# Expert-sum steps in pairs, and a tail ring of twelve steps, in a four-batch two-layer kernel

## The edit

In the loop, two neighbouring steps that are both in `scan` form a group. Scaling, clamp, Exp, reciprocal and product are done once for the group's four experts. The dot products of the whole next group are done before its scaling, so they run up to two steps ahead; in steps outside `scan` both dot products and the scaling of the next step now come before both adds. The loop's ring keeps four steps. In `last_sum`, eight more steps of rows are put into buffers that are free by then, each step has one semaphore for both gathers, and the scaled values have tiles of their own. Semaphores of the stages are given back before it.

```diff
+    def part(self, t, j):
+        return t[:, j % 2, 0:EG * (self.start_of[j + 1] - self.start_of[j])]
     def dve(self, dve, steps):
         self.chain = self.m.dve_chain.on(dve)
         for n in range(self.dve_n, min(self.dve_n + steps, self.last)):
-            more = n + 1 < self.last
+            j = self.group_of[n]
+            after, more = self.start_of[j + 1], self.start_of[j + 1] < self.last
             if n == self.first:
-                for i in range(EG):
-                    self.dot(dve, n, i)
-                self.scale(dve, n)
-            if more:
-                self.dot(dve, n + 1, 0)
-            self.weight(dve, n)
+                self.dots(dve, after - 1)
+                self.scale(dve, 0)
+            if n == after - 1 and more:
+                self.dots(dve, self.start_of[j + 2] - 1)
+                self.scale(dve, j + 1)
+            elif more:
+                self.dots(dve, after)
+            if n == self.start_of[j]:
+                self.weight(dve, j)
             for i in range(EG):
-                if i and more:
-                    self.dot(dve, n + 1, i)
-                if i == EG - 1 and more:
-                    self.scale(dve, n + 1)
                 self.add(dve, n, i)
...
-def last_sum(nc, s, m, sem):
+def last_sum(nc, d, s, m, sem):
+    DEEP, FRESH = 12, s.first + EBUF
...
+    def rows(n):
+        if n >= FRESH and (n - FRESH) % DEEP < len(more):
+            return more[(n - FRESH) % DEEP]
+        return s.s.rows[:, n % EBUF, :, :]
...
         def _(pool):
-            for n in range(s.first, STEPS - EBUF):
-                pool.wait_ge(sem("t_add"), n - s.first + 1)
-                pool.wait_ge(sem("t_part"), n - s.first + 1)
-                s.gather(n + EBUF)
+            for n in range(FRESH, STEPS):
...
+                if n - DEEP >= s.first:
+                    pool.wait_ge(sem("t_add"), n - DEEP - s.first + 1)
+                    pool.wait_ge(sem("t_part"), n - DEEP - s.first + 1)
+                t, g = s.at(n)
+                for i in range(EG):
+                    nc.gpsimd.indirect_dma_start(
+                        out=rows(n)[:, i, :], out_offset=None, in_=d["experts"],
+                        in_offset=bass.IndirectOffsetOnAxis(ap=m.idx[:, t, g.start + i:g.start + i + 1], axis=0)
+                    ).then_inc(landed(n), 16)
...
+            def dots(n):
+                for i in range(EG):
+                    if n < FRESH:
+                        dve.wait_ge(sem(f"t_in{n % EBUF}{i}"), s.b * (16 * STEPS // EBUF) + 16 * (n // EBUF + 1))
+                    elif i == 0:
+                        dve.wait_ge(landed(n), 16 * EG * ((n - FRESH) // DEEP + 1))
```

More of the change, by code:

```diff
@@ L122, in program @@
         sems, made = {}, {}
-        first = ctx.enter_context(ExitStack())
+        first, stages = ctx.enter_context(ExitStack()), ctx.enter_context(ExitStack())
+        owner = [ctx]
         def sem(name):
             if name not in sems:
-                sems[name] = (first if name.startswith("q_") else ctx).enter_context(nc.semaphore(name))
+                stack = first if name.startswith("q_") else ctx if name.startswith("t_in") else owner[0]
+                sems[name] = stack.enter_context(nc.semaphore(name))
             return sems[name]
@@ L174, in program @@
         m.sum.rows = m.ring[:].rearrange("p (n i x) -> p n i x", n=EBUF, i=EG)
[L175 to L178, removed]
+        m.sum.z = sb("sum_z", [P, 2, 2 * EG])
+        m.sum.w = sb("sum_w", [P, 2, 2 * EG])
+        m.sum.zp = sb("sum_zp", [P, 2, 2 * EG])
+        m.sum.ez = sb("sum_ez", [P, 2, 2 * EG])
         m.sum.stat = sb("sum_stat", [P, 6])
@@ L188, in program @@
         once = set(sems)
+        owner[0] = stages
         def batch(b, beside, before):
@@ L208, in program @@
             batch(b, before, before)
-        last_sum(nc, ExpertSum(nc, d, BATCH - 1, out, m, sem, (), NEW_STEPS, STEPS, "t"), m, sem)
+        stages.close()
+        for name in [n for n in sems if n not in once and not n.startswith("t_in")]:
+            del sems[name]
+        owner[0] = ctx
+        last_sum(nc, d, ExpertSum(nc, d, BATCH - 1, out, m, sem, (), NEW_STEPS, STEPS, "t"), m, sem)
 def col(m, name, i):
@@ L1985, in __init__ @@
         self.nc, self.d, self.b, self.out, self.m, self.s, self.sem = nc, d, b, out, m, m.sum, sem
-        self.dve_n = self.act_n = self.pool_n = first
+        self.dve_n = self.act_n = self.pool_n = self.dotted = first
+        self.start_of, self.group_of = [], {}
+        n = first
+        while n < last:
+            self.start_of.append(n)
+            size = 2 if n in scan and n + 1 in scan and n + 1 < last else 1
+            for k in range(n, n + size):
+                self.group_of[k] = len(self.start_of) - 1
+            n += size
+        self.start_of.append(last)
         self.zp, self.done, self.z, self.added = (f"{tag}_{x}" for x in ("zp", "act", "z", "add"))
@@ L2023, in act @@
         for n in range(self.act_n, min(self.act_n + steps, self.last)):
-            act.wait_ge(self.sem(self.zp), n - self.first + 1)
+            j = self.group_of[n]
+            if n != self.start_of[j]:
+                continue
+            act.wait_ge(self.sem(self.zp), j + 1)
             if n in self.scan:
-                e = self.s.ez[:, n % 2, :]
+                e = self.part(self.s.ez, j)
                 self.act_chain.step(A(e, e, ACT.Exp, scale=-1.0))
@@ L2029, in act @@
             else:
-                ins = A(self.s.w[:, n % EBUF, :], self.s.zp[:, n % 2, :], ACT.Silu)
+                ins = A(self.part(self.s.w, j), self.part(self.s.zp, j), ACT.Silu)
             ins.then_inc(self.sem(self.done), 1)
@@ L2035, in dot @@
     def dot(self, dve, n, i):
-        t, g = self.at(n)
+        j = self.group_of[n]
         dve.wait_ge(self.sem(f"t_in{n % EBUF}{i}"), self.b * (16 * STEPS // EBUF) + 16 * (n // EBUF + 1))
-        down = self.s.rows[:, n % EBUF, i, 0:DP]
-        self.nc.vector.tensor_tensor_reduce(out=down, in0=down, in1=self.m.ht[:, t, :], scale=1.0, scalar=0.0, op0=ALU.mult,
-                                            op1=ALU.add, accum_out=self.s.z[:, n % EBUF, i:i + 1]).then_inc(self.sem(self.z), 1)
@@ L2043, in scale @@
[L2043 to L2047, removed]
+        down, at = self.s.rows[:, n % EBUF, i, 0:DP], (n - self.start_of[j]) * EG + i
+        self.nc.vector.tensor_tensor_reduce(out=down, in0=down, in1=self.m.ht[:, n // NEG, :], scale=1.0, scalar=0.0,
+                                            op0=ALU.mult, op1=ALU.add,
+                                            accum_out=self.s.z[:, j % 2, at:at + 1]).then_inc(self.sem(self.z), 1)
@@ new lines, in dots, with scale @@
+    def dots(self, dve, n):
+        for k in range(self.dotted, n + 1):
+            for i in range(EG):
+                self.dot(dve, k, i)
+        self.dotted = max(self.dotted, n + 1)
+    def scale(self, dve, j):
+        n, end = self.start_of[j], self.start_of[j + 1]
+        dve.wait_ge(self.sem(self.z), EG * (end - self.first))
+        V, zp, pr = self.nc.vector, self.part(self.s.zp, j), self.m.pr[:].rearrange("p t e -> p (t e)")
+        ins = V.tensor_tensor(zp, self.part(self.s.z, j), pr[:, EG * n:EG * end], ALU.mult)
@@ L2048, in scale, with weight @@
         if n in self.scan:
             self.chain.step(ins)
-            ins = V.tensor_scalar(self.s.ez[:, n % 2, :], zp, EXP_MIN, None, ALU.max)
+            ins = V.tensor_scalar(self.part(self.s.ez, j), zp, EXP_MIN, None, ALU.max)
         ins.then_inc(self.sem(self.zp), 1)
[L2053 to L2058, removed]
+    def weight(self, dve, j):
+        dve.wait_ge(self.sem(self.done), j + 1)
+        if self.start_of[j] in self.scan:
+            V, e = self.nc.vector, self.part(self.s.ez, j)
@@ L2059, in weight @@
             self.chain.step(V.reciprocal(e, e))
-            self.chain.step(V.tensor_tensor(self.s.w[:, n % EBUF, :], e, self.s.zp[:, n % 2, :], ALU.mult))
+            self.chain.step(V.tensor_tensor(self.part(self.s.w, j), e, self.part(self.s.zp, j), ALU.mult))
     def add(self, dve, n, i):
-        t, g = self.at(n)
-        x, k = self.m.xr[:, t, :], (n - self.first) * EG + i
+        j, k = self.group_of[n], (n - self.first) * EG + i
+        x, at = self.m.xr[:, n // NEG, :], (n - self.start_of[j]) * EG + i
@@ L2065, in add @@
         if k:
             dve.wait_ge(self.sem(self.added), k)
-        self.nc.vector.scalar_tensor_tensor(x, self.s.rows[:, n % EBUF, i, DP:], self.s.w[:, n % EBUF, i:i + 1], x,
+        self.nc.vector.scalar_tensor_tensor(x, self.s.rows[:, n % EBUF, i, DP:], self.s.w[:, j % 2, at:at + 1], x,
                                             ALU.mult, ALU.add).then_inc(self.sem(self.added), 1)
@@ L2114, in stored, with landed @@
         eng.wait_ge(self.sem("out_done"), NT * 16)
-def last_sum(nc, s, m, sem):
+def last_sum(nc, d, s, m, sem):
+    DEEP, FRESH = 12, s.first + EBUF
     diag = m.xT[:, 0, 0:2 * P].rearrange("p (n l) -> p n l", n=2)
```

(54 more changed lines are left out.)

## What the kernel has to compute

```python
de = down_embed[indices]                       # 256 wide
ue = up_embed[indices]                         # 512 wide
z = jnp.einsum('btd,bthkd->bthk', h, de)
z = silu(z * jax.nn.softmax(sc, axis=-1))
out = jnp.einsum('bthk,bthkd->btd', z, ue)
x = layernorm(x + out)
```

## The kernel as it stood

| | us |
|---|---|
| median of 3 runs (lowest, highest) | 4381.44 (4369.49, 4382.13) |
| the profiled execution | 4377.87 |
| its span | 4376.1 |
| busy TensorE, VectorE, ScalarE, GpSimd | 3600.0, 2805.3, 1461.0, 1516.4 |
| first matmul of `last_sum` | starts at 4033.9 |
| VectorE idle before dot products, for gathered rows | 177.7 |
| VectorE idle before reciprocals, for ScalarE | 50.5 |

### One profiled run, no edit

How to read it: one execution, slowest core, us unless ns; L and a number is a source line. 1 busy time by engine, 2 the same in 40 slices (tenths; PEclk the granted TensorE clock), 3 DMA queues, 4 the chain that set the end, 5 groups by cost and what they waited for, 6 DMA issues and landing times. The chain is left out here.

```text
span 4376.1 us, 84335 instructions
## 1 busy us (share of the span) xinstructions
PE 3600.0 (82%) x33462; PEld 2423.8 (55%) x33462; DVE 2805.3 (64%) x7569; ACT 1461.0 (33%) x3917; POOL 1516.4 (35%) x1460
## 2 busy tenths in 40 slices
PE   6779999888787889897778889987778789987676
PEld 3444487784443377794443368776444357876111
DVE  4652534266777767666768667756787676757665
ACT  3431433224431433233541333322542333322222
POOL 2101211013446433232437243321446353322776
PEclk9979989898888979898889878988989888988655
DMA  4121000143346423244437322343435532344887
GB/s 143 45 78 58 20 3 2 73 147 123 109 129 225 135 59 96 98 159 155 131 109 234 125 87 75 115 143 132 149 116 183 178 105 78 87 163 172 293 289 260
DMA packets 105894, 556.04 MB, mean 127 GB/s; under 512 B 19600, under 2 KB 19984, under 8 KB 97936
## 3 DMA queue, kind: packets, MB, share of 16 engines
q0 software_dynamic: 81920, 402.72, 29.5%
q1 hardware_dynamic: 20976, 143.08, 8.6%
q10 hardware_dynamic: 2592, 4.72, 0.3%
HBM read 541.54 MB, written 8.91 MB: 126 GB/s over the span
## 5 line engine op out<-in xcount | busy, mean ns | idle before, releaser
L2003 POOL DMA_INDIRECT ring<-experts_dram,idx x1024 | 1058.2, 1033 | 1556.6 <-DVE xr L2067 1194.2
L2067 DVE SCALAR_TENSOR_TENSOR xr<-ring,sum_w,xr 128x512 f32<-128x512 f32 x778 | 596.7, 767 | 102.9 <-ACT sum_w L2030 95.5
L2040 DVE CUSTOM_DVE_ANT_0 ring<-ring,ht 128x256 f32<-128x256 f32 x1024 | 472.9, 463 | 199.7 <-DMA ring<-experts_dram,idx 177.7
L686 ACT ACTIVATE s_pre<-bank,s_ncs 128x128 f32<-128x128 f32 x1024 | 286.9, 374 | 317.9 <-PE bank L521 174.2
L1213 PE MATMUL bank<-g_work 64*64 64x64 f32 x9728 | 330.3, 223 | 5.6 <-issue 5.5
L2137 PE MATMUL bank<-ring,xT 128*128 128x512 f32 x246 | 236.6, 1068 | 119.4 <-ACT xT L2150 119.1
L1213 PEld LDWEIGHTS bank<-g_work 64*64 64x64 f32 x9728 | 318.9, 138 | 14.9 <-issue 13.2
L765 DVE TENSOR_TENSOR s_cv<-s_pre,s_g 128x512 f32<-128x512 f32 x256 | 215.4, 865 | 145.8 <-ACT s_pre L686 145.7
L1360 ACT COPY g_work<-bank 128x512 f32<-128x512 f32 x288 | 156.2, 588 | 380.3 <-PE bank L1213 380.3
L532 PE MATMUL bank<-s_cv,s_xd 128*32 128x128 f32 x2048 | 121.4, 316 | 127.7 <-DVE s_cv L765 127.4
L2137 PEld LDWEIGHTS bank<-ring,xT 128*128 128x128 f32 x246 | 58.6, 295 | 296.0 <-ACT xT L2150 294.9
(11 more groups left out here) (340 smaller groups left out, 6981.7 us busy)
## 6 DMA issues: line engine op xcount, KB each, us to landing
ring<-experts_dram,idx POOLq DMA_INDIRECT x1024, 4.5
slotA<-w_xbc_dram SPq DMA_DIRECT2D x5, 2560.0 KB, 9.1
slotB<-w_z_dram SPq DMA_DIRECT2D x5, 2048.0 KB, 13.6
slotC<-w_o_dram SPq DMA_DIRECT2D x5, 2048.0 KB, 18.0
slotA<-w_qkv_dram SPq DMA_DIRECT2D x4, 2048.0 KB, 8.9
slotB<-w_qkv_dram SPq DMA_DIRECT2D x4, 2048.0 KB, 15.0
slotC<-w_z_dram SPq DMA_DIRECT2D x4, 2048.0 KB, 9.2
slotA<-w_o_dram SPq DMA_DIRECT2D x4, 2048.0 KB, 8.8
```

The costliest lines, as they stand in the source:

```text
L686: ins = A(lb[:, n % 2, i, :], bank[n % 2][:, i * P:(i + 1) * P], ACT.Exp, bias=ncs[:, t, h:h + 1])
L2003: self.nc.gpsimd.indirect_dma_start(out=self.s.rows[:, n % EBUF, i, :], out_offset=None, in_=self.d["experts"], in_offset=bass.IndirectOff ...
L2040: self.nc.vector.tensor_tensor_reduce(out=down, in0=down, in1=self.m.ht[:, t, :], scale=1.0, scalar=0.0, op0=ALU.mult, op1=ALU.add, accum_ ...
L2067: self.nc.vector.scalar_tensor_tensor(x, self.s.rows[:, n % EBUF, i, DP:], self.s.w[:, n % EBUF, i:i + 1], x, ALU.mult, ALU.add).then_inc( ...
```

## Measured

The kernel now needs 0.88% less time.

The changed kernel takes 4332.24 us (median of 5 runs, 4330.96 to 4347.15) against 4372.34 us before (5 runs, 4369.49 to 4382.13). The ratio is 0.9912, 95% interval 0.9896 to 0.9929. It was forecast at 4382 us, from a kernel before at 4381 us (its first three runs); five runs put that kernel at 4372 us. The runs of the experiments were taken at other times, with the kernel before at 4376.77 or 4374.71 us beside them, so a difference between medians of two such groups carries up to 4 us that the ratios do not.

A forecast was written before the change was run, and what follows sets the result against it. It took GpSimd's gathers to bound the closing sum, and VectorE-ScalarE handoffs and TensorE waits to limit loop savings. Kernel before 4381 us, plus 9 us closing sum, minus 8 us loops, gave 4382 us, range 4345 to 4415.

The forecast's parts named there:

- A deeper tail ring: Closing sum: twelve ring steps do not raise the rate, as GpSimd hardly waits for free slots (65.9 us idle, 0.32 us each).
- The add moves 0.46 us later: Closing sum: waiting for the second gather pushes the add deeper into the next gather, 0.17 us per step, taken as 12 us.
- An earlier start: Closing sum: starting earlier takes 3 us off the 12 us cost, leaving +9 us.
- The small sigmoid operations: Loops: pairs save 24 us in the mixer and 28 us in the delta rule, counted as 12 us and 4 us.
- the discount: Loops: mixer's 24 us halved to 12 us for VectorE-ScalarE handoffs; delta rule's 28 us cut to 4 us for TensorE waits.
- the closing sum's term: Closing sum: +9 us, from 12 us for later adds less 3 us for an earlier start.
- Back-to-back adds and dots further ahead: Loops: with the same four slots, gathers have a step less of slack; both together cost 8 us.
- The forecast's own way to a faster kernel: Closing sum adds fall between gathers, 0.2 us off 119 steps, with full loop savings: 4320 us; chance of faster 0.32.

## Review

### Why the prediction was wrong

The measured time, 4332 us, lies 13 us under the forecast range of 4345 to 4415 us. Of the 50 us between it and the forecast of 4382 us, 9 us lie in the time taken for the kernel before (4381 us, 4372 us with more runs): the change was forecast at +1 us and gave -40 us.

The main cause of the 40 us is the pairing of steps in the loops: with pairs undone, and all else as changed, the kernel takes 4382.5 us against 4332.2 us, 50 us more (41 us by the ratios to the kernel before, 47.5 us by the loops' stretch in the profiles). The new closing sum gives another 10 to 15 us of the whole time: with it and the old loops the kernel took 14.6 us less than before, and with the new loops and the old closing sum it took 10 us (by the ratios) to 14 us (by the medians) more than the changed kernel; the stage itself went from 342.2 us to 320.1 us. The new order of dot products and adds takes back some 20 us: with it and the new closing sum, but no pairs, the kernel took 4382.5 us, with the closing sum alone 4360.2 us (22 us by the medians, 18 us by the ratios).

Point by point:

- *A deeper tail ring does not raise the rate, since GpSimd hardly waits for slots.* Right in the main for the kernel before: with the ring of twelve alone the closing sum went from 342.2 us to 333.9 us, 4.2 us of it the earlier start and 3.8 us the pauses between gathers; the mean gather stayed at 1.041 us. But the step overlooked that the other half of the change would create such waits. With both dot products of a step waiting for the second gather and a ring of four the pauses beyond the usual 0.30 us grew from 3.6 us to 11.8 us; with the ring of twelve there are none.
- *The add moves 0.46 us later, deeper into the gather behind it: 0.17 us a step lost, 12 us in the sum.* This step failed in its sign. The add did move later, but gathers got shorter, 1.04 to 0.98 us in the mean, 14 us over 238 of them. I had taken any overlap as a cost, from one row where the add had started 0.48 us before the gather. In the traces it matters which starts first and by how much. Before, 62 of 238 gathers began 0.1 to 0.5 us after an add had begun, and took 1.28 us in the mean (1.44 us at 0.1 to 0.2 us, 1.13 us at 0.4 to 0.5 us); after, only 7 do. Where the add starts 0.1 to 0.3 us behind the gather's start, 52 gathers took 0.950 us in the mean. With a separate wait for each gather, and nothing else changed, the adds moved back and the mean rose to 1.041 us. A later add is not free everywhere: where it starts 0.3 to 0.5 us behind the gather's start, as with 37 gathers of the changed kernel and 4 of the kernel before, they took 1.10 us in the mean, which leaves some 6 us in the closing sum. So the forecast's cost is there, but small beside what was saved. The Trainium skill, page "SBUF — State Buffer", section "SBUF: two separate sides", says that a VectorE instruction with two SBUF inputs (against a GpSimd instruction that reads SBUF) and a GpSimd instruction lock a shared port pair, the one that starts first holding it for its whole instruction while the other fully blocks. The lengthened gathers agree with it in part (0.95 us becomes 1.43 us when one starts 0.14 us into a 0.75 us add). The rest does not show here: an add starting 0.25 us into a gather keeps its 0.75 us and the gather its 0.95 us. Dot products also read two tiles, and the 94 gathers of the changed kernel's closing sum with only dot products begun behind their start took 0.946 us in the mean.
- *An earlier start gives 3 us.* Right, 4.2 us: the first gather starts 1.3 us before the first matmul, where it started 2.9 us behind it.
- *The small sigmoid operations: 52 us of VectorE's work saved, 16 us of them on the path.* The work was sized rightly (52.9 us measured), and the discount failed by 31 us, as much as the closing sum's term (+9 us forecast, -22 us in the stage): the stretch of the loops shortened by 47.5 us, 28.7 us in the mixer and 18.9 us in the delta rule and the end of the pass, though the last two also move by some 10 us between profiles of the same loops. The forecast had halved the mixer's saving because VectorE waits 0.66 us for ScalarE after a round, and counted 4 of 28 us in the delta rule because its levels wait for TensorE. Those waits did not take up the saving: the one in the mixer is 0.67 us after the change, and the round is 0.25 us shorter. TensorE is 82% busy over the span, but idle where it matters: in the mixer it waits for VectorE's product with the decays (126.7 us without pairs, 112.2 us with them). In such a hand-to-hand chain a microsecond of VectorE is close to a microsecond of time. Pairing also took 24.5 us of work from ScalarE, which the forecast did not price, and no run tells how much of the 47.5 us is due to that.
- *Back-to-back adds and dots further ahead cost 8 us.* The term was too small: back-to-back adds alone cost 20 us, and what the dots further ahead cost is part of the pairing's net gain and was not measured alone. The mechanism, less slack for gathers, was right for the feed-forward stage. There both adds of a step stand behind the second dot product, so rows that are late hold back the adds, which free the slots for the next gathers: the wait for rows grew from 28 to 61 us and that for ScalarE's weight fell from 54 to 27 us. With the old order put back only for unpaired steps the stage fell from 621.0 to 608.3 us, and the kernel to 4322.1 us. In the mixer another thing happened: with the order alone it took 10 us longer, and VectorE was 11 us busier there with the same instructions, for a reason that is not shown. VectorE's wait for rows over all loops went from 55 us to 103 us by the order and to 141 us with the pairs.

The forecast's own way to a faster kernel, 4320 us with the adds between the gathers and the loop savings in full, came nearest, 12 us from the measured time. Its saving in the loops nearly held (47.5 of 52 us); its 0.2 us off each of 119 steps was 0.12 us. By its own terms it comes to about 4310 us, as 4320 us still holds the 9 us that it denies, so the number's closeness is partly luck.

What stays open: how much of the closing sum's 22 us reaches the whole time, since two pairs of kernels that differ in it alone gave 10 to 15 us; why the new order makes VectorE busier; and how the pairing's gain divides between VectorE and ScalarE.

### What to carry to other kernels

Where engines hand work to each other step by step, value an operation saved on the engine that the others wait for at close to its full time, unless the trace shows that engine waiting afterwards for something that the saving does not move; the share of busy time over the span says nothing on that. When two engines disturb each other, look at which one starts first and how far in the other starts before pricing the overlap, since moving an operation by half a microsecond can turn a loss into a gain. And in a short ring, look at whether the work that frees a slot stands behind the work that waits for the next rows: in the feed-forward stage here that cost 12 us, though it hid half of another wait.

### What the runs showed of the hardware

An indirect gather on GpSimd takes 0.94 to 0.95 us undisturbed, with 0.30 us between two of them even when nothing is waited for. It takes up to 1.47 us when it starts 0.1 to 0.2 us after an add of three 128x512 f32 operands has begun on VectorE, about 0.95 us when the add starts 0.1 to 0.3 us behind it, and 1.10 us in the mean when the add starts 0.3 to 0.5 us behind it. Dot products of two 128x256 f32 operands that began behind a gather's start did not lengthen it (94 gathers, 0.946 us in the mean).

Small operations of VectorE do not grow with twice the elements at this size: reciprocal on 128x2 took 0.16 us and on 128x4 0.17 us, and the scaling 0.16 us for both.
